# One GNN kernel: look-ups of source places split over two stages, an addend moved to TensorE, and a bias added by VectorE while it copies

## The chip, the cores and the metric

The kernel runs on one core of a Trainium2 chip. The metric is the device time of one execution in microseconds (us). Three executions of the kernel before took 6177.63, 6188.65 and 6192.43 us, with the median 6188.65 us. The engines are named as the profile names them: PE is TensorE (PEld is its weight load), DVE is VectorE, ACT is ScalarE, POOL is GpSimd, and SP is the engine that issues the plain DMAs. An engine's name with a q behind it is its instruction queue.

## The reference, cut to what matters

A graph of 50000 nodes and 25000 edges (sorted by destination) goes through four blocks, each added to its input and layer-normalised:

```python
x = _layernorm(x + L0(x))   # GraphSAGE mean: relu([x, mean of neighbours] @ W + b), row-normalised
x = _layernorm(x + L1(x))   # attention over edges
x = _layernorm(x + L2(x))   # two GCN convolutions with layer norms, then a projection
x = _layernorm(x + L3(x))   # two GAT layers with 4 heads, each followed by elu
```

The last line matters most here. A GAT layer computes `h = x @ W`, weighs the rows of the sources with a softmax over the edges of each destination, sums them by destination and adds a bias `b`. Self loops are added, so a node without incoming edges keeps its own row. `elu(p)` is written by the kernel as `min(exp(p), 1) + max(p, 0)`, which is elu + 1; a layer norm does not see the constant 1.

## The kernel before, in words

**Two halves.** Every node is put into one of two tables. The low half holds nodes that have incoming edges (in the order of the edge tiles), the high half holds the others. Each half has 198 tiles of 128 rows with 256 floats. All loops run over 99 pairs of tiles. The low half needs gathers of source rows by index; the high half needs only row-wise work, so its stages are laid beside stages of the low half or of the index work.

**How a stage is ordered.** A stage is a block in which each engine has its own program. `in_turn` writes it out: rounds r = 0, 1, 2, ...; a step listed as (lag, kind, f) runs in round r when r - lag has the parity `kind`, for the pair (r - lag) / 2. So each pair takes two rounds, and an even and an odd round alternate. Plain steps run in the order of the list. Steps that `yield` (they wait for their own earlier instruction) are advanced in turns behind them. Engines meet only at semaphores (`need`, `landed`, `freed`). At the end of a stage is a barrier of all engines.

**Rings.** Buffers are rings of 3 or 9 pairs; GpSimd's gathers run at most 9 pairs (`RG`) ahead of the engines.

**The stages that the change touches:**

1. `node_order` (L623): DVE and PE count nodes into bins (`bins`, L806 and L809; the list `order` is written by L824). Beside it GpSimd looks up `nodelo`, the node of each low slot (`hole`, L679, 198 look-ups of one column of 128 indices each). `LEAD = 99` of them come first; after a wait for `asked` at 3, which the list `order` gives, comes one loop over 99 pairs with two row gathers for the high half of SAGE (`sage.gather`, L989) and one more hole each. When all have landed, 198 scatters write `code` (L692), then two look-ups of `lastpos` (L696) and 198 look-ups of `srcpos`, the row of each edge's source (L700). PE, ACT and DVE meanwhile run the high half of SAGE (`HiSage`) and then, when that is stored, the high half of the two convolutions (`HiConvolutions`), whose loads on SP are L2174.
2. `sage_phase` (from L1703): GpSimd gathers four tiles for each pair (`rows` by `src`, `xlo` by `nodelo`); PE sums (L1763), transposes, and multiplies (L1777, L1780). This stage doesn't read `srcpos`. The next stage (`edge_scores`, look-ups L1957) does.
3. `first_gat_phase` (from L2701): the low half of the first GAT layer's sums together with the second layer's product; beside it `HiLastGat` (L1612) finishes the high half of the output. The steps of DVE before, with their lags: `lifts` 5, `joins` 3, `carries` 2, `hots` 0, and from the high half `weights` 7 and `ys` 3 (kind 1). The rows of the second layer (`po`, 2 x 264 columns of PSUM) are made by PE with a product of ones and the bias (L2787, bf16) followed by two products (L2789), and ACT copies them to `p2` (L2810). The high half's `ys` makes `exhi = min(exhi, 1) + abovehi` (L1668) and then `yhi = exhi - 1 + x3hi` (L1673), both on DVE. GpSimd has two gathers (L989) and two scatters of the high half (L1631) for each pair.

PSUM in this stage holds `pg` (2 banks), `pv` (1) and `po` (2).

The last stage (`last_gat_phase`) already does for its own half what the change does for the high half: PE adds `x3` and `above` with two products by the identity (L2943, L2944), and DVE makes `y` in one instruction (L3007) that reads the PSUM bank.

Of the kernel before, what the change touches and what calls it, by code (L numbers as in the profile page):

```python
# [9 lines left out]
ALU = mybir.AluOpType  # L10
ACT = mybir.ActivationFunctionType
# [35 lines left out]
NCHUNK = ETILES // CHUNK  # L47

# [573 lines left out]

def node_order(nc, a, g):  # L623

    LEAD = 99
    PARTS, PERBANK = 3, 50
    with Phase(nc) as ph:
# [30 lines left out]
        with nc.Block() as block:  # L658
# [12 lines left out]
            def _(pool):  # L671
# [13 lines left out]
                for m in range(PAIRS):  # L685
                    sage.gather(pool, m)
                    hole(LEAD + m)
                pool.wait_ge(held, ETILES * 16)
# [10 lines left out]
                for t in range(ETILES):  # L699
                    pool.indirect_dma_start(g["srcpos"][:, t:t + 1], None, g["code"],  # L700
                                            bass.IndirectOffsetOnAxis(g["src"][:, t:t + 1], 0), bounds_check=N - 1,
                                            oob_is_err=False).then_inc(srced, 16)
                pool.wait_ge(srced, (ETILES + 2) * 16)
# [908 lines left out]
class HiLastGat:  # L1612


    def __init__(self, ph, g):
        R, RG = 3, 9
        self.g, self.R, self.RG = g, R, RG
        row = [P, GT, D]
        self.passed = ph.sem("passed_hi")
        self.p, self.ex, self.above, self.x3 = ([ph.sb(f"{k}{s}", row) for s in range(R)] for k in ("phi", "exhi", "abovehi", "x3hi"))  # L1620
        self.y, self.o = ([ph.sb(f"{k}{s}", row) for s in range(RG)] for k in ("yhi", "ohi"))
        self.stat = Batches(ph, "hi")
        self.loaded, self.in_x3 = ph.ring("in_p", R), ph.ring("in_x3", R)
        self.scattered = ph.ring("scattered", RG)
        self.exped, self.lifted, self.added, self.made = (ph.sem(n + "_hi") for n in ("exped", "lifted", "added", "made"))
        self.ps, self.x3s = tiled(g["p2"], NQ), tiled(g["x3"], NQ)
# [10 lines left out]
    def on_sync(self, sp):  # L1637
        def loads(t):
            need(sp, self.exped, t, back=self.R)
            load(sp, self.ps, self.p, self.loaded, t, ETILES)  # L1640
            need(sp, self.added, t, back=self.R)
            load(sp, self.x3s, self.x3, self.in_x3, t, ETILES)
        return [(0, 1, loads)]

    def on_scalar(self, act):
        def elus(t):
            s = t.slot(self.R)
            landed(act, self.loaded, t, 16)
            need(act, self.added, t, back=self.R)
            act.activation(self.ex[s][:], self.p[s][:], ACT.Exp)  # L1650
            act.activation(self.above[s][:], self.p[s][:], ACT.Relu).then_inc(self.exped, 1)

        def stds(t):
            self.stat.roots(act, t, self.g["eps"][:])

        def outs(t):
            need(act, self.stat.weighed, t)
            freed(act, self.scattered, t, 16 * GT)
            self.stat.scaled(act, self.o[t.slot(self.RG)], self.y[t.slot(self.RG)], t).then_inc(self.made, 1)
        return [(12, 1, outs), (5, 1, stds), (2, 1, elus)]  # L1660

    def on_vector(self, dve, steps):
        R, stat = self.R, self.stat

        def ys(t):
            s, r = t.slot(R), t.slot(self.RG)
            need(dve, self.exped, t)
            dve.scalar_tensor_tensor(self.ex[s][:], self.ex[s][:], 1.0, self.above[s][:], ALU.min, ALU.add).then_inc(self.lifted, 1)  # L1668
            yield
# [11 lines left out]
        return [(7, 1, weights), (3, 1, ys)]  # L1681
# [21 lines left out]
def sage_phase(nc, a, g):  # L1703
# [4 lines left out]
    with Phase(nc) as ph:  # L1708
# [16 lines left out]
                                "normed", "added", "made", "marked"))  # L1725
        x1s, marks = tiled(g["x1"], NQ), tiled(g["marks"], NQ)
        with nc.Block() as block:
            @block.gpsimd
            def _(pool):
                pool.wait_ge(zeroed, 1)  # L1730
                for m in range(PAIRS):
# [6 lines left out]
                    gathers(pool, xlo[s], x, g["nodelo"], m, got_x[s])  # L1738

# [961 lines left out]
def first_gat_phase(nc, g):  # L2701
# [3 lines left out]
    with Phase(nc) as ph:  # L2705
# [30 lines left out]
        with nc.Block() as block:  # L2736
# [29 lines left out]
            def _(pe):  # L2766
# [16 lines left out]
                def products(t):  # L2783
                    need(pe, copied, t)
                    need(pe, rowed, t, back=1)
                    for j in range(GT):
                        pe.matmul(po[:, j, 0:CW], g["ones3"][:], g["b2"][:], start=True, stop=False)  # L2787
                        for c in range(2):
                            last = pe.matmul(po[:, j, 0:CW], vT[t.slot(R)][:, c, j, :], g["g2w"][:, c, :], start=False, stop=(c == 1))  # L2789
                    last.then_inc(product, 1)  # L2790
                in_turn(pe, [(6, 0, transposes), (8, 0, products), (1, 0, sums)])

            @block.scalar
            def _(act):
# [10 lines left out]

                def rows_(t):
                    need(act, product, t)
                    freed(act, out_p2, t, 16)
                    freed(act, out_sc, t, 16)
                    act.activation(p2[t.slot(R)][:], po[:, :, 0:CW], ACT.Copy).then_inc(rowed, 1)  # L2810
                in_turn(act, [(7, 0, copies), (9, 0, rows_), (4, 0, elus)] + hi.on_scalar(act))

            @block.vector
            def _(dve):
# [36 lines left out]

                def lifts(t):
# [4 lines left out]
                in_turn(dve, [(5, 0, lifts), (3, 0, joins), (2, 0, carries), (0, 0, hots)] + hi.on_vector(dve, steps), steps, links=(2, 1), rounds=3)  # L2857
# [185 lines left out]
```

## Time and profile before

| what | us |
|---|---|
| median of three executions | 6188.65 |
| the profiled execution: its own time | 6192.48 |
| the profiled execution: its span | 6190.8 |
| PE busy | 4553.6 (74%) |
| DVE busy | 4729.3 (76%) |
| ACT busy | 3154.2 (51%) |
| POOL busy | 3394.6 (55%) |
| mean granted clock of PE, as a share of full speed | 0.884 |

The span runs from the first to the last instruction of the profiled execution. Busy shares are means over stages that have different limits, so they say little about one stage. Index work in `node_order` and SAGE's high half run from about 260 to 1412 us, `sage_phase` from 1423 to 2037 us, and `first_gat_phase` from 4621 to 5275 us. In the rows, a time in front is the start from the beginning of the span; "x4" is four instructions in one row; square brackets hold the idle time of the engine just before and what ended it.

### The profile page before, as it was taken

The page shows a single profiled execution, that of the slowest core. Times are in us where ns is not written, and L with a number is a line of the kernel's source. Part 1 is how long each engine was busy: PE and PEld are TensorE (multiplying, and loading weights), DVE is VectorE, ACT ScalarE, POOL GpSimd, SP SyncE. Part 2 cuts the span into 40 slices and gives each one's busy share as a digit, 9 for nine tenths or more (in the row PEclk, how much of TensorE's full clock was granted, in tenths as well). Part 3 has the DMA queues.
Part 4 walks back from the last instruction along what each step waited for, and adds up shares of the span by engine and source line. Part 5 has one row for each costly group of instructions (what it writes and reads, how often), then busy time and mean ns, then how long its engine had stood idle before and what let it go on. Part 6 is the DMA issues. An engine that isn't in the chain of part 4 may idle for free. (4 is left out here: it accounts for less than half of the span.)

```text
span 6190.8 us, 108855 instructions
## 1 busy us (share of the span) xinstructions
PE 4553.6 (74%) x23950; PEld 3633.1 (59%) x23950; DVE 4729.3 (76%) x16303; ACT 3154.2 (51%) x6743; POOL 3394.6 (55%) x3190
## 2 busy tenths in 40 slices
PE   1528769977999699697777799996958888005776
PEld 1214447865777588576666688885745555004665
DVE  6927767866888688797988788887569998208887
ACT  0008866754666355255444455553738888003555
POOL 0277777776775660264433322223747775764776
PEclk6869989988999899799999899998979999557887
DMA  3005679633443677376666566665848887204665
GB/s 67 1 11 193 197 148 161 177 125 103 142 142 116 202 245 241 124 250 207 197 186 192 186 211 208 207 204 156 224 132 251 252 252 218 59 3 130 190 192 160
DMA packets 695304, 1030.99 MB, mean 167 GB/s; under 512 B 233289, under 2 KB 293147, under 8 KB 694974
## 3 DMA queue, kind: packets, MB, share of 16 engines
q1 hardware_dynamic: 561662, 766.68, 40.4%
q0 software_dynamic: 133312, 261.08, 15.8%
q14 instruction: 266, 2.18, 0.1%
q8 instruction: 64, 1.05, 0.1%
HBM read 608.15 MB, written 420.58 MB: 166 GB/s over the span
## 5 line engine op out<-in xcount | busy, mean ns | idle before, releaser
L989 POOL DMA_INDIRECT rows<-t_p,srcpos x396 | 436.2, 1102 | 256.4 <-POOLq L140 136.2
L989 POOL DMA_INDIRECT rows<-t_z,srcpos x198 | 200.9, 1015 | 542.9 <-PE pa L2542 437.0
L1957 POOL DMA_INDIRECT got<-t_scores,srcpos x396 | 420.7, 1062 | 127.5 <-issue 127.5
L989 POOL DMA_INDIRECT rows<-t_x,srcpos x198 | 197.8, 999 | 376.3 <-POOLq L140 276.3
L989 POOL DMA_INDIRECT rows<-t_xz,srcpos x198 | 199.8, 1009 | 337.5 <-PE pa L2382 257.9
L679 POOL DMA_INDIRECT nodelo<-t_holes,rankx x198 | 249.9, 1262 | 189.8 <-DMA t_holes<-holesT 129.8
L1032 DVE SCALAR_TENSOR_TENSOR aT<-aT,wside 128x2 f32<-128x2 f32 x1584 | 275.5, 216 | 45.4 <-ACT aT L1792 9.7
L1631 POOL DMA_INDIRECT out_dram<-ohi,order x198 | 217.3, 1098 | 144.0 <-ACT ohi L1608 92.9
L974 PE MATMUL bank<-ident,xs 128*128 128x128 f32 x792 | 127.1, 284 | 214.3 <-DMA xs<-in_x_dram,order 176.5
L982 PE MATMUL po<-w6T,aT 128*128 128x256 f32 x792 | 206.8, 406 | 77.2 <-DVE aT L1032 77.1
L2902 POOL DMA_INDIRECT out_dram<-o,nodelo x198 | 214.8, 1085 | 82.5 <-issue 52.0
L989 POOL DMA_INDIRECT rows<-in_x_dram,src x198 | 213.5, 1078 | 78.9 <-issue 58.5
L2789 PE MATMUL po<-g2w,vT 128*128 128x264 f32 x792 | 256.4, 451 | 0.0
L2943 PE MATMUL base<-x,ident 128*128 128x256 f32 x396 | 157.2, 485 | 130.5 <-ACT above L2955 127.4
L700 POOL DMA_INDIRECT srcpos<-t_code,src x198 | 217.6, 1099 | 63.2 <-issue 63.2
L692 POOL DMA_INDIRECT t_code<-lopos,nodelo x198 | 209.2, 1057 | 71.5 <-issue 68.8
L974 PEld LDWEIGHTS bank<-ident,xs 128*128 128x128 f32 x792 | 92.6, 143 | 264.4 <-DMA xs<-in_x_dram,order 204.4
L989 POOL DMA_INDIRECT xlo<-in_x_dram,nodelo x198 | 204.2, 1031 | 73.8 <-issue 61.1
L1122 ACT ACTIVATE xTs<-bank 128x512 f32<-128x512 f32 x99 | 56.9, 575 | 362.5 <-PE bank L974 362.5
L1957 POOL DMA_INDIRECT got<-t_marks,srcpos x198 | 201.9, 1020 | 64.2 <-issue 64.2
L989 POOL DMA_INDIRECT xs<-in_x_dram,order x198 | 198.8, 1004 | 60.4 <-issue 57.3
L1780 PE MATMUL po<-w,xT 128*128 128x256 f32 x792 | 229.0, 412 | 0.0
(592 smaller groups left out, 16518.0 us busy)
## 6 DMA issues: line engine op xcount, KB each, us to landing
t_x<-x SPq DMA_DIRECT2D x198, 256.0 KB
t_p<-p SPq DMA_DIRECT2D x198, 256.0 KB
phi<-t_p SPq DMA_DIRECT2D x198, 256.0 KB, 3.3
plo<-t_p SPq DMA_DIRECT2D x198, 256.0 KB
t_x<-x1s SPq DMA_DIRECT2D x99, 256.0 KB
t_xz<-x1s SPq DMA_DIRECT2D x99, 256.0 KB
xs<-t_x SPq DMA_DIRECT2D x99, 256.0 KB
t_z<-zhi SPq DMA_DIRECT2D x99, 256.0 KB
```

The source lines that it names most:

```text
L679: pool.indirect_dma_start(g["nodelo"][:, t:t + 1], None, g["holes"], bass.IndirectOffsetOnAxis(rankx[:, t:t + 1], 0), bounds_check=LO - 1, ...
L692: pool.indirect_dma_start(g["code"], bass.IndirectOffsetOnAxis(g["nodelo"][:, t:t + 1], 0), lopos[:, t:t + 1], None, bounds_check=N - 1, o ...
L700: pool.indirect_dma_start(g["srcpos"][:, t:t + 1], None, g["code"], bass.IndirectOffsetOnAxis(g["src"][:, t:t + 1], 0), bounds_check=N - 1 ...
L974: last = pe.transpose(bank[:, c, j, :], x[:, j, c * P:(c + 1) * P], ident[:])
L982: ins = pe.matmul(bank[:, j, 0:hi - lo], xT[:, c, j, :], w[:, c, lo:hi], start=first and c == 0, stop=(c == 1))
L989: pool.indirect_dma_start(out[:, j, :], None, table, bass.IndirectOffsetOnAxis(idx[:, m * GT + j:m * GT + j + 1], 0), bounds_check=table.s ...
L1032: last = dve.scalar_tensor_tensor(aT[:, :, j, c:c + 1], p[:, :, c:c + 1], w[:, turn.tile(j), side], aT[:, :, j, c:c + 1], ALU.mult, ALU.add)
L1631: pool.indirect_dma_start(self.g["out"], bass.IndirectOffsetOnAxis(self.g["order"][:, ETILES + m * GT + j:ETILES + m * GT + j + 1], 0), se ...
L1780: last = pe.matmul(po[:, j, :], part[s][:, c, j, :], g["w0"][:, 2 * k + c, :], start=False, stop=(k == 1 and c == 1))
L1957: pool.indirect_dma_start(got[:, t, :], None, src, bass.IndirectOffsetOnAxis(g["srcpos"][:, t:t + 1], 0), bounds_check=P * NQ - 1, oob_is_ ...
L2789: last = pe.matmul(po[:, j, 0:CW], vT[t.slot(R)][:, c, j, :], g["g2w"][:, c, :], start=False, stop=(c == 1))
L2902: pool.indirect_dma_start(g["out"], bass.IndirectOffsetOnAxis(g["nodelo"][:, m * GT + j:m * GT + j + 1], 0), o[m % RG][:, j, :], None, bou ...
```

## The change

- `node_order`: `LEAD` is 16 in place of 99, and the 83 holes that are left come after the loop of pairs. Of the 198 look-ups of `srcpos`, the first `EARLY = 60` stay where they were.
- `sage_phase`: GpSimd does the other 138 look-ups, one or two behind the gathers of each pair, and waits for them at the end of its program.
- `HiLastGat`: PE gets a step `bases` (lag 3), two identity products for each tile into three new PSUM banks; DVE's `ys` is one instruction that reads the bank (lag 4 in place of 3), and later steps move by one round.
- `first_gat_phase`: the product of ones and bias is gone; the step `rows_` leaves ACT, and is on DVE (lag 9, first in the odd round) one instruction that reads `po` and adds the bias `gb2`.

```diff
 def node_order(nc, a, g):
-    LEAD = 99
+    LEAD = 16
...
                 for m in range(PAIRS):
                     sage.gather(pool, m)
                     hole(LEAD + m)
+                for t in range(LEAD + PAIRS, ETILES):
+                    hole(t)
...
-                for t in range(ETILES):
-                    pool.indirect_dma_start(g["srcpos"][:, t:t + 1], None, g["code"], ...
-                pool.wait_ge(srced, (ETILES + 2) * 16)
+                for t in range(EARLY):
+                    source_place(pool, g, t, srced)
+                pool.wait_ge(srced, (EARLY + 2) * 16)
...
 class HiLastGat:
+        self.base = [ph.ps(f"basehi{s}", row) for s in range(R)]
...
-            need(sp, self.added, t, back=self.R)
+            need(sp, self.laid, t, back=self.R)
             load(sp, self.x3s, self.x3, self.in_x3, t, ETILES)
...
+        def bases(t):
+            s = t.slot(self.R)
+            need(pe, self.exped, t)
+            landed(pe, self.in_x3, t, 16)
+            need(pe, self.added, t, back=self.R)
+            for j in range(GT):
+                pe.matmul(self.base[s][:, j, :], ident[:], self.x3[s][:, j, :], start=True, stop=False)
+                last = pe.matmul(self.base[s][:, j, :], ident[:], self.above[s][:, j, :], start=False, stop=True)
+            last.then_inc(self.laid, 1)
+        return [(3, 1, bases)]
...
-        return [(12, 1, outs), (5, 1, stds), (2, 1, elus)]
+        return [(13, 1, outs), (6, 1, stds), (2, 1, elus)]
...
-            need(dve, self.exped, t)
-            dve.scalar_tensor_tensor(self.ex[s][:], self.ex[s][:], 1.0, self.above[s][:], ALU.min, ALU.add).then_inc(self.lifted, 1)
-            yield
-            need(dve, self.lifted, t)
-            landed(dve, self.in_x3, t, 16)
+            need(dve, self.laid, t)
             need(dve, self.made, t, back=self.RG)
-            dve.scalar_tensor_tensor(self.y[r][:], self.ex[s][:], -1.0, self.x3[s][:], ALU.add, ALU.add).then_inc(self.added, 1)
+            dve.scalar_tensor_tensor(self.y[r][:], self.ex[s][:], 1.0, self.base[s][:], ALU.min, ALU.add).then_inc(self.added, 1)
...
-        return [(7, 1, weights), (3, 1, ys)]
+        return [(8, 1, weights), (4, 1, ys)]
...
 def sage_phase(nc, a, g):
                     gathers(pool, xlo[s], x, g["nodelo"], m, got_x[s])
+                    for t in range(EARLY + m * (ETILES - EARLY) // PAIRS, EARLY + (m + 1) * (ETILES - EARLY) // PAIRS):
+                        source_place(pool, g, t, srced)
+                pool.wait_ge(srced, (ETILES - EARLY) * 16)
...
 def first_gat_phase(nc, g):
-                        pe.matmul(po[:, j, 0:CW], g["ones3"][:], g["b2"][:], start=True, stop=False)
                         for c in range(2):
-                            last = pe.matmul(po[:, j, 0:CW], vT[t.slot(R)][:, c, j, :], g["g2w"][:, c, :], start=False, stop=(c == 1))
+                            last = pe.matmul(po[:, j, 0:CW], vT[t.slot(R)][:, c, j, :], g["g2w"][:, c, :], start=(c == 0), stop=(c == 1))
...
-                in_turn(pe, [(6, 0, transposes), (8, 0, products), (1, 0, sums)])
+                in_turn(pe, [(6, 0, transposes), (8, 0, products), (1, 0, sums)] + hi.on_tensor(pe))
...
-                    act.activation(p2[t.slot(R)][:], po[:, :, 0:CW], ACT.Copy).then_inc(rowed, 1)
-                in_turn(act, [(7, 0, copies), (9, 0, rows_), (4, 0, elus)] + hi.on_scalar(act))
+                in_turn(act, [(7, 0, copies), (4, 0, elus)] + hi.on_scalar(act))
...
+                def rows_(t):
+                    need(dve, product, t)
+                    freed(dve, out_p2, t, 16)
+                    freed(dve, out_sc, t, 16)
+                    dve.tensor_tensor(p2[t.slot(R)][:], po[:, :, 0:CW], g["gb2"][:].rearrange("p (a c) -> p a c", a=1).to_broadcast([P, GT, CW]),
+                                      ALU.add).then_inc(rowed, 1)
...
-                in_turn(dve, [(5, 0, lifts), (3, 0, joins), (2, 0, carries), (0, 0, hots)] + hi.on_vector(dve, steps), steps, links=(2, 1), rounds=3)
+                in_turn(dve, [(9, 0, rows_), (5, 0, lifts), (3, 0, joins), (2, 0, carries), (0, 0, hots)] + hi.on_vector(dve, steps), steps, links=(2, 1), rounds=3)
```

## Rows read from the trace of the kernel before

**Rows 1.** Windows: stretch, its length, busy time of each engine (instructions), clock, DMA share, GB/s
```profile
442.00:839.00 397.00, 312.33 (x1359) 191.44 (x1360) 292.62 (x1500) 321.79 (x954) 304.91 (x297) 0.98 0.58 188
900.00:1117.00 217.00, 198.18 (x1064) 169.50 (x1062) 172.88 (x529) 154.15 (x311) 161.87 (x153) 1.00 0.99 159
1131.00:1352.00 221.00, 216.29 (x1185) 188.68 (x1183) 197.52 (x597) 173.58 (x350) 171.78 (x153) 1.00 0.50 175
1431.00:1850.00 419.00, 400.83 (x2105) 318.76 (x2105) 345.29 (x1708) 279.15 (x760) 324.81 (x310) 0.97 0.48 141
4640.00:5250.00 610.00, 489.93 (x2126) 339.17 (x2127) 583.59 (x1522) 503.43 (x866) 420.28 (x372) 0.92 0.81 246
```

**Rows 2.** Timeline, start of the look-ups: start, length, engine, line, operation
```profile
263.74 0.37 DVE L824 CAST order<-orders 128x396 int32<-128x396 f32 x1
...
268.00 4.08 POOL L679 DMA_INDIRECT nodelo<-t_holes,rankx  x1 [129.78 <-DMA t_holes<-holesT]
...
336.37 3.06 POOL L679 DMA_INDIRECT nodelo<-t_holes,rankx  x1 [0.30 <-issue]
...
339.74 1.00 POOL L679 DMA_INDIRECT nodelo<-t_holes,rankx  x1 [0.30 <-issue]
```

**Rows 3.** Timeline, last gather of SAGE's high half, and first load of the convolutions
```profile
834.86 1.00 POOL L989 DMA_INDIRECT xs<-in_x_dram,order  x1 [0.30 <-issue]
...
837.72 0.66 PE L974 MATMUL bank<-ident,xs 128*128 128x128 f32 x4 [1.39 <-DMA xs<-in_x_dram,order]
...
874.30 1.76 SPq L2174 DMA_DIRECT2D xs<-t_x  x4
```

**Rows 4.** Timeline, end of the node stage and start of the next
```profile
1351.78 0.69 DVE L1355 TENSOR_TENSOR t<-t,yhi 128x512 f32<-128x512 f32 x1 [0.69 <-ACT t L1309]
...
1410.87 1.00 POOL L700 DMA_INDIRECT srcpos<-t_code,src  x1 [0.31 <-issue]
1422.75 0.07 DVE L1827 MEMSET sc<- 128x16 f32 x1 [70.27 <-PEq L140]
```

**Rows 5.** Timeline, end of the SAGE stage
```profile
1981.22 0.99 POOL L989 DMA_INDIRECT xlo<-in_x_dram,nodelo  x1 [0.30 <-issue]
...
2014.93 1.05 PE L1763 MATMUL pa<-hot,rows 128*128 128x128 f32 x8
...
2038.33 1.05 POOL L1954 DMA_INDIRECT lasts<-t_marks,lastpos  x1 [56.11 <-POOLq L140]
```

**Rows 6.** Timeline of DVE over one pair of the first GAT stage
```profile
4965.42 0.75 DVE L1001 BATCH_NORM_STATS2 st_hi<-yhi 128x6 f32<-128x256 f32 x2
...
4967.09 0.68 DVE L2847 TENSOR_TENSOR m<-plo,own 128x512 f32<-128x512 f32 x1
4967.81 0.69 DVE L2850 TENSOR_TENSOR u<-m,ag 128x512 f32<-128x512 f32 x1
...
4969.87 0.68 DVE L1668 SCALAR_TENSOR_TENSOR exhi<-exhi,abovehi 128x512 f32<-128x512 f32 x1
4970.47 0.48 DVE L2839 SCALAR_TENSOR_TENSOR ag<-ag,wlane,pg 128x256 f32<-128x256 f32 x1
4970.86 0.69 DVE L1673 SCALAR_TENSOR_TENSOR yhi<-exhi,x3hi 128x512 f32<-128x512 f32 x1
4971.59 0.75 DVE L1001 BATCH_NORM_STATS2 st_hi<-yhi 128x6 f32<-128x256 f32 x2
```

**Rows 7.** Timeline of PE: bias product, and one pair's identity products in the last stage
```profile
4967.81 0.28 PE L2787 MATMUL po<-b,ones 3*128 3x264 bf16 x1
...
5922.48 0.69 PE L2943 MATMUL base<-x,ident 128*128 128x256 f32 x2 [1.49 <-ACT above L2955]
...
5924.33 0.67 PE L2932 MATMUL pg<-rows,hot 128*128 128x256 f32 x2
```

**Rows 8.** Groups by line: DVE instructions that read PSUM (count, busy us, mean ns, idle before)
```profile
L2696 DVE TENSOR_TENSOR p<-po,gb 128x512 f32<-128x512 f32 x99 | 67.4, 681 | 0.0
L3007 DVE SCALAR_TENSOR_TENSOR y<-ex,base 128x512 f32<-128x512 f32 x99 | 66.6, 673 | 8.3 <-PE base L2944 8.3
```

More of the change, by code:

```diff
@@ L47 @@
 NCHUNK = ETILES // CHUNK
+EARLY = 60
 def build(nc, a, out):
@@ L620, in _, with source_place @@
                 link(last_)
+def source_place(pool, g, t, sem):
+    pool.indirect_dma_start(g["srcpos"][:, t:t + 1], None, g["code"], bass.IndirectOffsetOnAxis(g["src"][:, t:t + 1], 0),
+                            bounds_check=N - 1, oob_is_err=False).then_inc(sem, 16)
 def node_order(nc, a, g):
-    LEAD = 99
+    LEAD = 16
     PARTS, PERBANK = 3, 50
@@ L698, in _ @@
                                             oob_is_err=False).then_inc(srced, 16)
-                for t in range(ETILES):
-                    pool.indirect_dma_start(g["srcpos"][:, t:t + 1], None, g["code"],
-                                            bass.IndirectOffsetOnAxis(g["src"][:, t:t + 1], 0), bounds_check=N - 1,
-                                            oob_is_err=False).then_inc(srced, 16)
-                pool.wait_ge(srced, (ETILES + 2) * 16)
+                for t in range(EARLY):
+                    source_place(pool, g, t, srced)
+                pool.wait_ge(srced, (EARLY + 2) * 16)
             @block.tensor
@@ L1624, in __init__ @@
         self.scattered = ph.ring("scattered", RG)
-        self.exped, self.lifted, self.added, self.made = (ph.sem(n + "_hi") for n in ("exped", "lifted", "added", "made"))
+        self.exped, self.laid, self.added, self.made = (ph.sem(n + "_hi") for n in ("exped", "laid", "added", "made"))
+        self.base = [ph.ps(f"basehi{s}", row) for s in range(R)]
         self.ps, self.x3s = tiled(g["p2"], NQ), tiled(g["x3"], NQ)
@@ L1640, in loads, with on_tensor @@
             load(sp, self.ps, self.p, self.loaded, t, ETILES)
-            need(sp, self.added, t, back=self.R)
+            need(sp, self.laid, t, back=self.R)
             load(sp, self.x3s, self.x3, self.in_x3, t, ETILES)
         return [(0, 1, loads)]
+    def on_tensor(self, pe):
+        ident = self.g["ident"]
+        def bases(t):
[8 more added lines that the diff above has]
+        return [(3, 1, bases)]
     def on_scalar(self, act):
@@ L1725, in sage_phase @@
                                 "normed", "added", "made", "marked"))
+        srced = ph.sem("srced")
         x1s, marks = tiled(g["x1"], NQ), tiled(g["marks"], NQ)
```

4 lines of the change are left out of this document (removed).

## The prediction

> **What bounds the kernel now.** I read the view of busy time by stretches first, because the busy shares of the whole span (PE 74%, DVE 76%) average stages with different limits. It shows five stretches that matter here [rows 1]. While SAGE's high half runs (442 to 839 us), no compute engine is full: ACT is busy 322 of 397 us, and GpSimd issues 297 indirect DMAs in 397 us, one every 1.34 us. Such a row is about 1.0 us long with 0.30 us of issue behind it, so GpSimd sets the pace. While the convolutions run, TensorE is full: 198 of 217 us beside the scatters of `code` and 216 of 221 us beside the look-ups of `srcpos`. In the SAGE stage proper (1431 to 1850) TensorE is busy 401 of 419 us, and GpSimd issues 310 DMAs, one every 1.352 us. Four for each pair make 5.4 us, a little less than TensorE's pair, so GpSimd runs ahead until its ring is full. In the first GAT stage (4640 to 5250) DVE is busy 584 of 610 us, 96%, and sets the pace alone.
>
> Then I read the ends of the stages, where a bound shows as what came last. The convolutions' last DVE instruction starts at 1351.78, but GpSimd looks up sources until 1410.87, and the next stage opens at 1422.75, 11.9 us later [rows 4]. So 59 us of that stage belong to GpSimd alone. The SAGE stage ends the other way: the last gather starts at 1981.22, TensorE sums that pair only at 2014.93, and 23.4 us later the next stage issues its first look-up [rows 5].
>
> **The change, part 1: `LEAD` and the look-ups in the node stage.** The first hole starts at 268.00 and takes 4.08 us. As long as the bins run, one start every 3.37 us follows (336.37 to 339.74); after them it is 1.30 [rows 2]. The gathers wait for `order`, which is written at 263.74 [rows 2], so it is the 99 holes that hold them until 442. With 16 holes they can start at 268.0 + 4.4 + 15 x 3.37 = 323 us. Five DMAs still run at the slow pace, and the other 292 at 1.337 us [rows 1] take 390 us: the last gather starts at about 729, not 834.86 [rows 3], 106 us earlier. The 83 holes behind take 108 us, so the scatters start at about 838 as before: GpSimd gains nothing, but the high half does. The convolutions' loads follow the last gather by 39.4 us (834.86 to 874.30) [rows 3] and start at 768.
>
> The convolutions then lie beside the scatters for 34 us more. Their pace there is 1064 matmuls in 217 us, 4.90 per us, against 1185 in 221 us, 5.36 [rows 1]; that gives back 34 x 0.086 = 3 us. They end at 1352 - 106 + 3 = 1249. GpSimd has 62 look-ups behind the scatters in place of 200; beside the convolutions one costs 221 / 153 = 1.44 us [rows 1], so it is done at about 1128 + 90 = 1218 and is covered by the convolutions. The cover goes if they end before that. The wait behind the last work I take as 13 us (11.9 [rows 4], and a 256 KB store in place of a look-up). The next stage opens at 1262, **161 us earlier**.
>
> **Part 2: the 138 look-ups in the SAGE stage.** They stand in GpSimd's queue between one pair's gathers and the next. A pair then costs GpSimd 5.39 DMAs x 1.352 = 7.3 us, more than TensorE's 401 / 419 of a stage whose pair takes under 6. So GpSimd becomes the bound, and the ring no longer fills. After 8 us of memsets (1422.75 to 1431) [rows 1, 4] come 534 DMAs, the last two of them look-ups; the last gather starts 531 x 1.352 = 718 us later, at 1988. It lands in 2.9 us (834.86 to 837.72) [rows 3], and the drain of 23.4 us [rows 5] ends at 2014. Before it was 2038.33, so parts 1 and 2 together give **-24 us**: almost all that is won in one stage is paid back in the next. The price of one look-up decides it. Its ends are the 1.30 us of an undisturbed one [rows 2] and the 1.44 us beside the convolutions: -27 and +47 us on the stage. I take 1.352, measured in this very stage.
>
> Why GpSimd is stretched: under the bins a hole took 3.06 us and at once 1.00 when they were over [rows 2]. The Trainium skill, GPSIMD Engine Reference, section 1 (Specifications), says that GpSimd's SBUF interfaces are shared with VectorE and contend with its 2-port modes and with instructions that have two SBUF inputs. By that rule the number of slow look-ups at the start stays the same, whoever they serve, and the trace's 3.37 agrees that they are held. In the SAGE stage it would keep the look-ups above 1.30.
>
> **Part 3: DVE in the first GAT stage.** One pair of DVE runs from 4965.42 to 4971.59, 6.17 us [rows 6]. What counts is start to start, since rows overlap. Removed: `exhi` (L1668), 4969.87 to 4970.47, 0.60. `y` stays one instruction of 512 columns; with a PSUM operand it is 673 ns long in the last stage [rows 8], against 0.69 us here, so it costs the same 0.60. Added: the copy with the bias, 528 columns from PSUM. Its nearest row is 681 ns for 512 columns with the same operands [rows 8], so I take 0.60 + 0.02 = 0.62. So far the sum is +0.02. The order of the round gives something: `u` no longer follows `m` at once (0.72 becomes 0.60), since `y` comes between them, and the moments no longer follow `y` at once (0.73 becomes 0.60), since `u` does. On the other side the second `ag` now follows the first closely, about +0.05 (its row is 0.48 long, and only `own` is between). Sum: -0.60 + 0.62 - 0.12 - 0.13 + 0.05 = -0.18 us, x 99 = -18; one more round of drain costs 3. **-15 us.** Ends: -25 (both stalls gone and no new one) and +7 (below, TensorE).
>
> A rule speaks against this step. The Trainium skill, VectorE: DVE Perf Modes, section on the TRN2 errata, gives a fixed 120 cycles for an instruction that reads PSUM and 58 for one from SBUF at 0.96 GHz. By it the two PSUM reads would cost 2 x 62 cycles = 0.13 us a pair, an estimate of 13 us, and the step would bring -2 instead of -15. The rows disagree: 673 and 681 ns with PSUM against 680 to 690 without.
>
> **Part 4: TensorE and ACT there.** Eight identity passes took 5922.48 to 5924.33, 1.85 us with one gap [rows 7]; two bias products of 0.28 each go [rows 7]. By busy rows a pair is 490 / 98 = 5.0 us now and 5.0 + 1.85 - 0.56 = 6.3 after, which would pass DVE's 5.99. But those ends are modelled: counted by the pace of the convolutions, 28 matmuls at 221 / 1185 = 0.187 us are 5.2 us [rows 1]. I take the lower, because that pace is one of a full queue. Hence TensorE is covered by DVE with some 0.7 us; it costs nothing, and if the cover is gone the pair is 6.24, +7 us in all against now. ACT loses one copy a pair and was not full (503 of 610). GpSimd: 4 DMAs x (420 / 372 + 0.30) = 5.7 us a pair, under 5.99, but next in line [rows 1]. SP's load of `x3` is released by `laid`, a round earlier.
>
> **The sum.** -24 - 15 = -39. The profiled execution took 6192.5 us, so 6153.5; it lies 3.8 above the median of the runs, 6188.65, and against that median the forecast is **6150 us**, 0.6% faster. About 0.3%, 19 us, is what a measurement of this kernel can tell from no change.
>
> **Rivals.**
> (a) *The moved look-ups cost what they do beside the convolutions.* All 531 at 1.44: +47 us, so 6150 + 47 = 6197, no change. For it: a look-up of `srcpos` was 1.44 there. Against: gathers in the SAGE stage at 1.352, with DVE less dense after the change. 0.15.
> (b) *Slower: TensorE's clock in the GAT stage.* The granted clock there is 0.92 [rows 1], so about 16% of the time at 1.2 GHz, now hidden by TensorE's slack. A pair at 1.2 GHz would take 2 x 5.3 = 10.6 us; 16 pairs x (10.6 - 6.0) = 74 us, 6224. It decides from about 8% of the time at the lower clock, a mean of 0.96. Against: the convolutions show 1.00 with an engine as full as this one will be. The Trainium skill, TensorE: Matmul & The Clock Gate, Part 1, says the clock follows how busy the array was; the trace agrees, 1.00 at 98% busy and 0.92 at 80%. 0.10.
> (c) *The convolutions don't start earlier*, because something besides the holes holds them. The stage ends at 1352 + 13, and the total is 6150 + 103 = 6253. Against: `order` at 263.74. 0.04.
> (d) *TensorE bounds the GAT pair at 6.24:* 6150 + 22 = 6172. 0.08.
> (e) *Better:* look-ups at 1.30 and no new stall of `ag`: 6150 - 27 - 10 = 6113. 0.10.
> The forecast has 0.53.
>
> **Numbers.** Most of (a), 0.10, is within 0.3% of 6188.65, and so are (d), 0.06, and the near edge of the forecast, 0.06: same 0.22. Slower are (b) and (c), less a part of (b) in which only a few pairs are hit: 0.12. Faster is the rest, 0.66. The range takes in (e) and (a) and leaves out (b) and (c): 6113 to 6202.
>
> **What would show it.** Right: the node stage opens the next near 1262 and convolutions end after GpSimd; in the SAGE stage GpSimd waits for nothing and TensorE idles for gathers; the next stage opens near 2014; DVE's GAT pair is 6.0 us, with TensorE's clock at 0.97 or more. Wrong: a look-up pace over 1.42, a GAT pair over 6.2 with DVE waiting for `base` or `pg`, or convolutions that end near 1352.

## The result, and the profile after

The changed kernel takes 6124.71 us (median of 4 runs, 6120.66 to 6129.79) against 6187.85 of the kernel before beside it: a ratio of 0.9896, 95% interval 0.9883 to 0.9908. That is 63 us, 1.0% faster; 39 were forecast. The profiled execution has a span of 6118.9 us.

Where the time went is read from the first DVE instruction of each stage, a memset. The columns are the profiled executions of the two kernels and the forecast:

| stage opens, or length | before | after | forecast |
|---|---|---|---|
| SAGE stage opens | 1422.75 | 1235.06 | 1262 |
| look-ups behind it open | 2037.6 | 1979.6 | 2014 |
| SAGE stage, length | 614.9 | 744.5 | 752 |
| first GAT stage, length | 659.1 | 652.9 | 644 |
| whole span | 6190.8 | 6118.9 | 6152 |

So of the 72 us between the two profiled spans 58 come from the split of the look-ups and 6 from the GAT stage. The other 8 lie in stages that the change doesn't touch (the first GCN stage 6, the edge scores in front of the first GAT stage 4, the attention stage and the last GAT stage -1.5 and -2.6, the rest small), and the medians are only 63 apart: that is what one execution can differ from another.

The busy time by stretches, after; the stretches answer to [rows 1], with the convolutions in three pieces (before, beside and behind the scatters of `code`):

```profile
345.00:725.00 380.00, 306.63 (x1349) 189.91 (x1350) 292.41 (x1491) 317.40 (x943) 293.13 (x286) 0.99 0.58 193
765.00:865.00 100.00, 95.68 (x526) 83.57 (x526) 87.52 (x272) 76.66 (x155) 76.59 (x70) 1.00 0.60 161
870.00:1070.00 200.00, 194.32 (x1060) 169.25 (x1061) 175.18 (x532) 153.96 (x311) 150.06 (x136) 1.00 0.99 174
1070.00:1200.00 130.00, 128.20 (x702) 111.69 (x700) 117.19 (x359) 102.76 (x208) 96.30 (x87) 1.00 0.74 172
1250.00:1670.00 420.00, 354.46 (x1735) 269.68 (x1734) 287.81 (x1412) 232.76 (x628) 324.31 (x315) 0.95 0.36 109
...
4570.00:5180.00 610.00, 537.28 (x2732) 441.97 (x2732) 584.65 (x1527) 453.06 (x772) 437.66 (x372) 1.00 0.82 247
```

Three things are to be seen. In the SAGE stage TensorE is busy 354 of 420 us where it had 401 of 419, while GpSimd issues a DMA every 1.33 us (315 in 420): GpSimd has become the bound. In the GAT stage DVE is as full as before (585 of 610), and TensorE's clock is 1.00 where it was 0.92. Beside the scatters the convolutions run at 5.30 matmuls per us (1060 in 200), not 4.90.

The timeline at the ends of the node stage and of the SAGE stage answers to [rows 3 to 5]:

```profile
322.71 3.06 POOL L997 DMA_INDIRECT xs<-in_x_dram,order  x1 [0.30 <-issue]
...
725.52 1.00 POOL L997 DMA_INDIRECT xs<-in_x_dram,order  x1 [0.30 <-issue]
...
752.25 3.66 SPq L2197 DMA_DIRECT2D xs<-t_x  x8
...
1212.62 0.69 DVE L1363 TENSOR_TENSOR t<-t,yhi 128x512 f32<-128x512 f32 x1 [0.70 <-ACT t L1317]
...
1226.20 1.00 POOL L627 DMA_INDIRECT srcpos<-t_code,src  x1 [0.30 <-issue]
1235.06 0.07 DVE L1850 MEMSET sc<- 128x16 f32 x1 [21.76 <-PEq L142]
...
1243.04 1.00 POOL L997 DMA_INDIRECT rows<-in_x_dram,src  x1 [15.84 <-DVE rows L1854]
...
1957.03 0.99 POOL L627 DMA_INDIRECT srcpos<-t_code,src  x1 [0.30 <-issue]
1980.36 1.06 POOL L1977 DMA_INDIRECT lasts<-t_marks,lastpos  x1 [22.34 <-issue]
```

The gathers start at 322.71 and end at 725.52, both within 4 us of the forecast (323 and 729). In this trace the node stage is still ended by GpSimd, at 1226.20, 13.6 us behind the convolutions' last DVE instruction: the forecast had it the other way round. It is not always so. Seven of the runs below have the same node stage (experiments 1 and 4 to 8, with the two of experiment 6); in three of them (4, 5 and the first of 6) the convolutions end last, as in the trace of experiment 5, where GpSimd's last look-up starts at 1226.83:

```profile
1238.69 0.69 DVE L1363 TENSOR_TENSOR t<-t,yhi 128x512 f32<-128x512 f32 x1 [0.69 <-ACT t L1317]
1242.98 0.07 DVE L1850 MEMSET sc<- 128x16 f32 x1 [3.60 <-PEq L142]
```

One pair of DVE in the first GAT stage, to be laid beside [rows 6]:

```profile
4752.36 0.25 DVE L1015 BATCH_NORM_AGGREGATE mv_hi<-st_hi 128x2 f32<-128x6 f32 x2 [0.15 <-DVE st_hi L1009]
4752.61 0.69 DVE L2841 TENSOR_TENSOR rows<-rows,alpha 128x512 f32<-128x512 f32 x1
4753.22 0.48 DVE L2843 TENSOR_SCALAR hot<-iota,slot 128x128 f32<-128x128 f32 x2
4753.61 0.47 DVE L2850 SCALAR_TENSOR_TENSOR ag<-ag,wlane,pg 128x256 f32<-128x256 f32 x1
4754.01 0.16 DVE L2852 TENSOR_SCALAR own<-pg 128x8 f32<-128x8 f32 x1
4754.22 0.48 DVE L2855 SCALAR_TENSOR_TENSOR ag<-ag,wlane,pg 128x256 f32<-128x256 f32 x1
4754.62 0.70 DVE L2872 TENSOR_TENSOR p<-po,gb 128x528 f32<-128x528 f32 x1
4755.24 0.68 DVE L2879 SCALAR_TENSOR_TENSOR v<-ex,above 128x512 f32<-128x512 f32 x1
4755.84 0.68 DVE L2863 TENSOR_TENSOR m<-plo,own 128x512 f32<-128x512 f32 x1
4756.44 0.68 DVE L1692 SCALAR_TENSOR_TENSOR yhi<-exhi,basehi 128x512 f32<-128x512 f32 x1
4757.03 0.68 DVE L2866 TENSOR_TENSOR u<-m,ag 128x512 f32<-128x512 f32 x1
4757.64 0.74 DVE L1009 BATCH_NORM_STATS2 st_hi<-yhi 128x6 f32<-128x256 f32 x2
4758.53 0.25 DVE L1015 BATCH_NORM_AGGREGATE mv_hi<-st_hi 128x2 f32<-128x6 f32 x2 [0.15 <-DVE st_hi L1009]
4758.79 0.69 DVE L2841 TENSOR_TENSOR rows<-rows,alpha 128x512 f32<-128x512 f32 x1
```

From one product of `rows` to the next are 6.18 us, against the 6.17 of [rows 6]. The new row (L2872) takes 0.62 as forecast. `m` to `y` takes 0.60 and `u` to the moments 0.61, so both old stalls (0.72 and 0.73) are gone. Two new ones have come: `own` to the second `ag` takes 0.21 where `own` to the next instruction took 0.07, and the aggregation to the product of `rows` takes 0.25 to 0.26 where its successor followed after 0.17. Nothing is left of the gain in this pair.

This pair is one of the loop. `in_turn` writes the first 18 pairs out one after the other (two times 9) and puts the others into a loop of 9 pairs per iteration. In the part that is written out the same instructions stand in the same order, but `own` to `ag` takes 0.11 and the aggregation to `rows` 0.16:

```profile
4635.63 0.15 DVE L2852 TENSOR_SCALAR own<-pg 128x8 f32<-128x8 f32 x1
4635.74 0.48 DVE L2855 SCALAR_TENSOR_TENSOR ag<-ag,wlane,pg 128x256 f32<-128x256 f32 x1
...
4640.05 0.25 DVE L1015 BATCH_NORM_AGGREGATE mv_hi<-st_hi 128x2 f32<-128x6 f32 x2
4640.21 0.66 DVE L2841 TENSOR_TENSOR rows<-rows,alpha 128x512 f32<-128x512 f32 x1
```

Counted from product of `rows` to product of `rows`:

| pairs | before | after |
|---|---|---|
| 6th to 18th, written out, us a pair | 6.23 | 6.03 |
| 18th to 99th, nearly all in the loop, us a pair | 6.28 | 6.30 |

So the forecast gain is there in full where the code is written out, and none of it in the loop.

### The profile page after: what moved, and what is told of

Same layout as the page of the kernel before. It is cut to its first block and busy times, and to the rows that moved or that the text cites. A ratio compares the mean times of both kernels' runs of the same rounds, so it can differ in the third digit from the quotient of the medians.

```text
span 6118.9 us, 110026 instructions
## 1 busy us (share of the span) xinstructions
PE 4626.8 (76%) x24544; PEld 3743.7 (61%) x24544; DVE 4732.0 (77%) x16303; ACT 3105.5 (51%) x6644; POOL 3410.7 (56%) x3190
## 5 line engine op out<-in xcount | busy, mean ns | idle before, releaser
L997 POOL DMA_INDIRECT rows<-t_p,srcpos x396 | 458.5, 1158 | 255.8 <-POOLq L142 135.8
L627 POOL DMA_INDIRECT srcpos<-t_code,src x198 | 205.0, 1035 | 60.4 <-issue 59.5
L1009 DVE BATCH_NORM_STATS2 st_lo<-y 128x6 f32<-128x256 f32 x594 | 221.5, 414 | 3.4
L2404 PE MATMUL pa<-hot,rows 128*128 128x128 f32 x792 | 170.2, 299 | 71.2 <-DVE hot L2454 31.5
L1119 PE MATMUL bank<-w,xTs 128*128 128x256 f32 x792 | 223.9, 405 | 0.0
L990 PE MATMUL po<-w1T,aT 128*128 128x256 f32 x792 | 199.0, 394 | 30.7 <-DVE aT L1040 30.2
```

The costliest lines, as they stand in the source:

```text
L990: ins = pe.matmul(bank[:, j, 0:hi - lo], xT[:, c, j, :], w[:, c, lo:hi], start=first and c == 0, stop=(c == 1))
L997: pool.indirect_dma_start(out[:, j, :], None, table, bass.IndirectOffsetOnAxis(idx[:, m * GT + j:m * GT + j + 1], 0), bounds_check=table.s ...
L1009: last = dve.bn_stats(st[:, j, :], y[:, j, :])
L1119: last = pe.matmul(self.po[s][:, j, :], self.xT[s][:, c, j, :], g["w0"][:, c, :], start=False, stop=(c == 1))
```

## The experiments

Each was timed against the kernel before on the same chip in several rounds. Ratios are compared, since the kernel before itself had medians between 6185 and 6195 us.

**1. The split alone.** Only `LEAD`, the early holes and the two loops of look-ups, with the GAT stage of before.

```diff
-    LEAD = 99
+    LEAD = 16
```

> The kernel before with the split of the look-ups and LEAD = 16 alone, the GAT stage as before. Theory A (the two parts are independent, and nearly all comes from the look-ups): node stage opens the next near 1235, SAGE stage 745 us, GAT stage 659 us; total 58 us under the kernel before, about 6130. Rival B (the 6 us that the first GCN stage and the 4 us that the edge scores lost belong to the change, by some other route): total nearer to 6125 or 6140.

Measured: 6137.0 us, ratio 0.9907 (0.9892 to 0.9922), 57 us faster: theory A, 58. The split is nearly the whole change. The first GCN stage took 559 us here (564 before), but 558 to 567 in the runs below that have the changed kernel's program up to there, so its 6 us are no more than executions differ by, and nothing speaks for rival B.

**2. The GAT stage alone.** Both edits of the first GAT stage, with the look-ups of before.

```diff
-                in_turn(act, [(7, 0, copies), (9, 0, rows_), (4, 0, elus)] + hi.on_scalar(act))
+                in_turn(act, [(7, 0, copies), (4, 0, elus)] + hi.on_scalar(act))
```

> The kernel before with both edits of the GAT stage alone (identity products for the high half, row copy with bias on DVE). Theory A: DVE's pair goes from about 6.20 to 6.18 only, as its two new waits take back what the order gave; GAT stage 653 against 659 us, total 6 us less, 6182, within 0.2%. Rival B (as predicted, -15): 6173.

Measured: 6186.5 us, ratio 0.9991 (0.9981 to 1.0001). That is theory A (a ratio of 0.999), not the 15 us of the prediction (0.9976), and its GAT stage takes 653 us as forecast by A. The two ratios multiply to 0.9898, and the whole change is 0.9896: no effect of one part on the other is seen. By itself the edit of the GAT stage can hardly be told from nothing.

**3. The row copy on DVE, without the identity products.** The kernel before with `rows_` on DVE and the bias product gone, while DVE still makes `exhi` and adds `x3hi` itself.

```diff
-                in_turn(dve, [(5, 0, lifts), (3, 0, joins), ...
+                in_turn(dve, [(9, 0, rows_), (5, 0, lifts), (3, 0, joins), ...
```

> The kernel before with the row copy and bias on DVE alone, no product for it; the high half as before. Theory A (DVE is the bound and the copy costs it 0.62 us a pair): GAT stage 659 + 61 = 720 us, total about 6249, 1% slower. Rival B (the copy fills gaps of DVE, or the dropped bias products matter): under 30 us more, below 6218.

Measured: 6244.5 us, ratio 1.0074 (1.0058 to 1.0089), 51 us slower: near theory A (6249), far from B. A full DVE pays nearly the whole row: a pair of the loop takes 6.86 us against 6.28, so 0.59 of the 0.62; the stage is 52 us longer (711 against 659), as its drain is 4 us shorter. TensorE's clock in this stage fell to 0.87 with its busy share at 67%, where it was 0.92 at 80% [rows 1] and is 1.00 at 87% in the changed kernel.

**4. The identity products, without the row copy on DVE.** The changed kernel with the bias product and the copy on ScalarE as before.

```diff
+                        pe.matmul(po[:, j, 0:CW], g["ones3"][:], g["b2"][:], start=True, stop=False)
...
+                in_turn(act, [(7, 0, copies), (9, 0, rows_), (4, 0, elus)] + hi.on_scalar(act))
```

> The changed kernel with one step undone: ACT copies the second layer's rows again, and TensorE makes the bias with its product of ones; the high half's identity products stay. DVE's GAT pair loses 0.62 us (6.18 to 5.56). Theory A (TensorE is next: 1.3 sums, 0.5 transposes, 2 x 1.30 products with the bias, 1.75 identity products, 6.15 us a pair): the GAT stage keeps its 653 us, total as the changed kernel, 6120 to 6128. Rival B (GpSimd with 5.7 us is next, TensorE overlaps better than its rows say): 0.45 us a pair less, GAT stage 610 us, total about 6080.

Measured: 6180.0 us, ratio 0.9981 (0.9971 to 0.999), by the ratios 53 us slower than the changed kernel. Both theories fell. The timeline of DVE in its GAT stage shows why; the second and third of these rows come back once in every 9 pairs:

```profile
4729.27 0.25 DVE L1015 BATCH_NORM_AGGREGATE mv_hi<-st_hi 128x2 f32<-128x6 f32 x2 [0.15 <-DVE st_hi L1009]
4734.12 0.69 DVE L2848 TENSOR_TENSOR rows<-rows,alpha 128x512 f32<-128x512 f32 x1 [4.60 <-issue]
...
4737.55 0.48 DVE L2857 SCALAR_TENSOR_TENSOR ag<-ag,wlane,pg 128x256 f32<-128x256 f32 x1 [2.35 <-issue]
```

Between two such stops a pair takes 5.95 to 6.10 us, less than the 6.30 of the changed kernel's loop. At a stop DVE stands still for 3.8 to 4.8 us and again for 1.2 to 2.6, and "issue" says that the profile shows nothing that it waits for. The gathers of the rows that it multiplies had been issued 46 to 52 us before. TensorE then idles 5.6 us for want of DVE, and takes its next sums at half its clock (1.19 us for what took 0.59):

```profile
4726.97 0.59 PE L2796 MATMUL pg<-rows,hot 128*128 128x256 f32 x2
...
4738.77 1.19 PE L2796 MATMUL pg<-rows,hot 128*128 128x256 f32 x2 [5.61 <-DVE ag L2862]
```

There are eight such stops. Nine pairs are one iteration of the loop (18 rounds), and DVE's loop turns back eight times: each stop stands right behind the branch of DVE's sequencer (at 4729.41 for the rows above). The view of DMA queues has one more trace of it, the packets that carry instructions, here from 4650 to 5150 of the changed kernel and then of this one:

```profile
q14 instruction: 10, 0.08, 0.1%
```

```profile
q14 instruction: 44, 0.36, 0.2%
```

That looks as if the loop body of an engine were fetched anew in each iteration. The next runs ask of which engine, and why.

**5. TensorE's program made longer.** The changed kernel with two tiny matmuls for each pair, whose results are overwritten.

```diff
                     for j in range(GT):
+                        pe.matmul(po[:, j, 0:8], g["ones3"][:], g["b2"][:, 0:8], start=True, stop=True)
```

> The changed kernel with two more matmuls for each pair in the first GAT stage, of 3 x 8 bf16 into po, which the products then overwrite. They cost TensorE some 0.1 us a pair, which its 0.7 us of slack hides, but they make its program of a round as long as that of the kernel with the rows on ScalarE. Theory A (TensorE's loop body of 9 pairs no longer stays resident and is fetched again in each of its iterations): DVE and PE stand still for 4 to 6 us once every 9 pairs, the profile counts some 40 more packets on the instruction queue (265 become about 305), the stage is 30 to 45 us longer and the kernel takes 6155 to 6170. Theory B (TensorE was full there, and that alone made the stalls): nothing of this, 6122 to 6130.

Measured: 6129.1 us, ratio 0.9891 (0.9875 to 0.9908), the changed kernel's; 265 packets over the span, no stops. Theory A fell.

**6. TensorE's program made shorter.** The kernel of experiment 4 with the identity products over both row tiles at once.

```diff
-            for j in range(GT):
-                pe.matmul(self.base[s][:, j, :], ident[:], self.x3[s][:, j, :], start=True, stop=False)
-                last = pe.matmul(self.base[s][:, j, :], ident[:], self.above[s][:, j, :], start=False, stop=True)
-            last.then_inc(self.laid, 1)
+            flat = [k[s][:].rearrange("p j c -> p (j c)") for k in (self.base, self.x3, self.above)]
+            pe.matmul(flat[0], ident[:], flat[1], start=True, stop=False)
+            pe.matmul(flat[0], ident[:], flat[2], start=False, stop=True).then_inc(self.laid, 1)
```

> As the kernel with the rows on ScalarE and the bias product, but the identity products of the high half take both row tiles at once (512 columns): 2 in place of 4 a pair, the same columns. TensorE's program becomes shorter than in the changed kernel. Theory A (program length): no stall every 9 pairs, about 265 instruction packets, TensorE bounds the pair at 5.8 to 5.95 us against 6.23, and the kernel takes 6090 to 6105. Theory B (a full TensorE stalls by itself): stalls stay, 6165 to 6185.

Measured: 6173.9 us, ratio 0.9963 (0.9949 to 0.9977); the stops stay, with 307 packets over the span. TensorE's program length is out. This is theory B's number, a full TensorE that stalls by itself, which stands until the next experiment. The same edit on the changed kernel:

> The changed kernel with the identity products two row tiles at a time and nothing else. Theory A: DVE bounds the pair at 6.18, its wait of 0.54 us every 9 pairs is not TensorE's, and nothing changes: 6120 to 6129. Theory B (TensorE's round is on the path through base or pg): up to 15 us faster, 6110.

Measured: 6131.6 us, ratio 0.9896 (0.988 to 0.9913), the changed kernel's ratio. Theory A: TensorE isn't on the path there.

**7. DVE's loop moved.** What the kernel of experiment 4 and the first of experiment 6 share, and no kernel without stops so far, is DVE's program: with the row copy gone from it, its loop in this stage lies 25 instructions earlier and is shorter (279 instead of 299, counted in the compiled program). So the kernel of experiment 4 was given 32 memsets of one column each ahead of that loop.

```diff
+                for k in range(32):
+                    dve.memset(blank[:, k:k + 1], 0.0)
```

> The kernel with the rows on ScalarE and the bias product (6180 us), with 32 small memsets on DVE ahead of its loop in the first GAT stage (128 x 1 each, into a tile that nobody reads) and nothing else. TensorE's work is unchanged. Theory A (DVE fetches its loop body again in each iteration of 9 pairs, because of where in DVE's program the loop lies, 25 instructions earlier than in the changed kernel): the memsets move it, the 40 more packets on the instruction queue (306 against 265) go, the stops of 4 to 5 us every 9 pairs go with them, TensorE's clock is 1.00, a pair takes 6.03 as between the stops now, and the kernel takes 6100 to 6120, faster than the changed one by up to 20. Theory B (a full TensorE brings the stops): 306 packets and 6180 again.

Measured: 6107.0 us (6105.22 to 6108.29), ratio 0.9868 (0.9852 to 0.9885). Theory A holds in each of its numbers: 266 packets over the span, and no stop over 0.6 us where the loop turns back. Its GAT stage takes 632 us, with the memsets, where experiment 4 took 699: 8.3 us less for each of the eight stops. It beats both kernels, the changed one by about 17 us (0.9868 against 0.9896; the intervals just touch, and the stages are 632 and 653 us). Its windows show TensorE full without a gap at its full clock, 748 matmuls in 150 us, or 6.02 us for the 30 of a pair. So a full TensorE does not stall by itself, and theory B is out. DVE now waits for it (for `basehi`, 20.9 us in 500):

```profile
4900.00:5050.00 150.00, 150.00 (x748) 118.46 (x748) 137.42 (x367) 130.33 (x224) 111.15 (x102) 1.00 0.87 263
```

**8. The same in another stage.** The trace shows such stops elsewhere too, in every kernel. These are DVE's waits in the first GCN stage (2880 to 3420) of the changed one:

```profile
DVE own L2453 <- issue: 28.9, 8, 4.6
DVE t L2474 <- PE po L990: 13.9, 22, 2.1
DVE add L2461 <- issue: 11.9, 8, 2.2
```

```diff
+                for k in range(72):
+                    dve.memset(blank[:, k:k + 1], 0.0)
```

> As the one before, and 72 such memsets ahead of DVE's loop in the first GCN stage (with 88 in place of 32 in the GAT stage, so that its loop lies as there by multiples of 128 instructions). In that stage the changed kernel has 50 packets on the instruction queue and DVE stops for some 5 us in each of 8 iterations (41 us in all), after which TensorE runs a round at half its clock. Theory A: there too packets (50 become about 10) and stops go; the stage, 558 us, takes 40 to 60 less, and the kernel 6045 to 6080. Theory B (those stops have another cause): the stage stays at 555 to 565, and the kernel takes what the one before takes, or 6180.

Measured: 6103.6 us, ratio 0.9865 (0.9849 to 0.9881), no different from experiment 7. Its GAT stage has no stops, but in the GCN stage the 47 packets (2950 to 3400) stay, as many as in the changed kernel. The second stop of an iteration (L2461) is no longer listed, the first is:

```profile
DVE own L2457 <- issue: 30.6, 18, 4.2
```

The stage takes 551 us instead of 558, 2 of them for the memsets; in the other runs, without them, it took 558 to 568. Theory A is wrong for this loop, which has 357 instructions against 279 to 299: this shift doesn't cure it. No run tries other places or a shorter body.

The traces of all the kernels sort DVE's loops in the same way. Three of them, of 384 instructions (SAGE), 357 (first GCN stage) and 398 (second), bring 5 or 6 instruction packets in every iteration of every trace, with a stop of 2.9 to 4.9 us near its start. The others, of at most 314, bring 0 or 1, and the loop of 279 instructions is alone in doing either, according to its place.

**9. The lead without the split.** `LEAD` 16, all 198 look-ups in the node stage.

```diff
-                for t in range(EARLY):
+                for t in range(ETILES):
```

> The changed kernel with LEAD 16, but all 198 look-ups of srcpos in the node stage as before, none in the SAGE stage. Theory A (GpSimd ends the node stage, whatever the lead): its queue holds as many DMAs as before, so the next stage opens at 1410 to 1425 and the SAGE stage takes 615 again: 6124 + 188 - 130 = 6182, 6170 to 6190. Theory B (the lead alone carries the gain): 6140 or less.

Measured: 6186.7 us, ratio 0.9988 (0.9978 to 0.9998). Theory A. The convolutions end at 1243.4 (1242.71 and 0.69) and GpSimd looks up until 1404.69; the next stage opens at 1416.6 and takes 614.7:

```profile
1242.71 0.69 DVE L1363 TENSOR_TENSOR t<-t,yhi 128x512 f32<-128x512 f32 x1 [0.70 <-ACT t L1317]
```

```profile
1404.69 0.99 POOL L627 DMA_INDIRECT srcpos<-t_code,src  x1 [0.30 <-issue]
```

**10. The split without the lead.** `LEAD` 99, 60 and 138 look-ups.

> The changed kernel with the look-ups split, but LEAD 99 as before. Theory A: the convolutions end near 1350 and the next stage opens at about 1364 (before: 1423), while the SAGE stage still takes 744 in place of 615: 6124 + 129 = 6253, slower than before by 1%. Theory B (fewer look-ups beside the convolutions make them faster by over 20 us, or the SAGE stage is longer for another reason): under 6230.

Measured: 6250.1 us, ratio 1.0098 (1.0081 to 1.0115), slower than before by 1%. Theory A. The next stage opens at 1352 (1364 expected), 4.3 us behind the convolutions' last DVE instruction (1347.83), and its length is 743.9, the changed kernel's within 1 us. The lead alone gives 0.1%, some 7 us, and the split alone costs 60; together they give 57.

**11. Another split point.**

```diff
-EARLY = 60
+EARLY = 100
```

> The changed kernel with 100 look-ups of srcpos in the node stage and 98 in the SAGE stage (60 and 138). Theory A (GpSimd ends both stages, each DMA at 1.30 us beside either): 40 x 1.30 = 52 us move from the SAGE stage to the node stage and cancel, 6120 to 6132. Theory B (look-ups beside the convolutions are dearer, 1.44): 6 us slower and over.

Measured: 6134.7 us, ratio 0.9909 (0.9893 to 0.9926), which the interval doesn't tell from 0.9896. The traces do, a little: GpSimd ends at 1282.62 instead of 1226.20, 56.4 us for 40 look-ups, or 1.41 each; the SAGE stage is 52.3 us shorter, 1.31 each. A look-up is dearer beside the convolutions, as theory B had it, which makes 4 us. The stage behind SAGE opens 7.5 us later; the other 3.4 are a longer wait behind the last look-up (12.3 us in place of 8.9), which has no cause here.

## Why the prediction was right, and where its sizes were off

The way and the mechanism of the main part, the look-ups, were right. Of the surplus, 27 us come from the opening of the SAGE stage and 7 from its length; the GAT stage gave 9 less than forecast, and 8 came from stages of which the forecast said nothing.

**Parts 1 and 2, forecast -24, measured -58.** The mechanism is shown from both sides (experiments 1, 9, 10): the holes hold the gathers, the look-ups end the stage, and only both edits together free the convolutions. Two terms of the node stage were mis-sized, and most of the surplus of the result over the forecast is theirs.

The node stage: 1235 instead of 1262. "The convolutions' loads follow the last gather by 39.4 us" was 26.7 (725.52 to 752.25), and 26 to 28 in every run with `LEAD` 16; with `LEAD` 99 it is 37 to 39. I had carried it over as a constant: 13 us, and the last gather is 3.5 earlier than forecast. Before, the drain ran beside the scatters of `code`, and now it doesn't; that this is the cause is argued from the times, not tested. The wait behind the last work was taken as 13 us; it is 8.9 to 10 behind GpSimd's last look-up in the kernels with this node stage, and 4.3 behind the convolutions' last DVE instruction where that comes last (experiments 4, 5, 10 and the first of 6).

What the convolutions took is in part the chance of one trace: 460 us from first load to last DVE instruction (477 before; 481 forecast), but 455 to 486 in the eight traces with this node stage. Their pace beside the scatters (900 to 1100 us) was 962 to 1073 matmuls per 200 us in these eight, with DMA at 0.95 to 1.01 of its engines' time. That DMA sets the pace there is argued, and why it varies is open. So they end between 1207 and 1239, GpSimd's queue at 1225 to 1232 (1218 forecast), and the next stage opens at 1235 to 1244, whichever is last. "It is covered by the convolutions" was true in three of the eight and not in the profiled execution of the changed kernel.

The SAGE stage: 744.5 instead of 752. Its 534 DMAs took 1957.03 - 1243.04 = 714 us, 1.34 each; 1.352 was forecast. Rival (a), 1.44, is out here; rival (e), 1.30 for each DMA, too, though the look-ups alone come near it (1.31 by experiment 11).

**Part 3, forecast -15, measured -6 in the stage.** All removed and added rows had their forecast length, and the order of the round gave what it should: where the code is written out a pair is 0.20 us shorter than before (-0.18 forecast), and `own` to the second `ag` costs the 0.05 more that were put in (0.12 after 0.07). The step that failed is to take a sum for one order of instructions as good for the loop. There the second `ag` comes 0.21 behind `own` (+0.14 against before, of which 0.05 was put in), and the aggregation's successor costs 0.09 that I had not looked for, since the product of `rows` took the place of `v` behind it. Together 0.18 a pair: the whole gain. The seven traces with this order and no stops show both forms with the same times.

What differs between the two forms is in the records of DVE's sequencer. In the loop it runs register operations between the instructions (100 in 57 us, against 14 in 53 us of the part that is written out), and the trace has one of them just in front of each of the two late instructions. The kernel before has as many in its loop, but with a long instruction in front of them at these places. That they are what `ag` and `rows` wait for is argued from these records; no run takes them out.

Of the 6 us that remain, 3 come from the first 18 pairs, 5 from the drain behind the last product, where I had put +3, and the loop gives 2 back.

The Trainium skill, VectorE: DVE Perf Modes, in its section on the TRN2 errata, would by its figures, 120 cycles and 58, have the two PSUM reads cost 2 x 62 cycles more, which is an estimate. The trace disagrees still: `y` from PSUM has a mean of 665 ns here, against 688 for the `y` from SBUF that it replaces.

**Part 4, forecast 0, measured 0.** TensorE's pair has slack in the changed kernel (437 us busy in 500). Rival (b), the clock, went the other way: 1.00, with TensorE busier than before; it is in experiment 4 that a stop of DVE brings the half clock with it. Rival (d) would have been right in its mechanism with the bias product kept and the copy on ScalarE: TensorE bounds experiment 7, at 6.02. Rival (c) is out by the row at 322.71; experiment 10, where the convolutions do start late, took 6250 us, near its 6253.

The other 8 us of the total lie in stages that weren't changed. I have no cause for them, and the same stages vary by as much among the runs here (the first GCN stage: 558 in the changed kernel, 563 in experiment 7 and 567 in experiment 5, whose programs up to there are the same).

## What to carry to other kernels

When two edits each remove one of two things that end a stage, cost them together: one alone gave -7 us and the other +60 here, and both -57. A drain or a wait measured beside other traffic isn't a constant; look at what ran beside it. Read a pair's gaps in the loop, and again where the code is written out, before crediting an order of instructions with them. When a loop stops right behind its branch with nothing awaited, and instruction packets come at each iteration, try to move the loop of the engine that stops before believing anything about the edit that seemed to cause it: 32 memsets turned a version 53 us behind the changed kernel into one 17 us ahead of it. It is a trial and not a cure, for the loop of experiment 8 didn't answer to it.

## What the runs showed that was not expected

- Instruction fetch can decide a kernel. A DVE loop body that is fetched again cost 5 to 7 us of DVE in each iteration of 9 pairs, over 8 us with the half clock of TensorE behind it, 67 us in one stage. That it is fetching is read from the packets (44 instruction packets in 500 us against 11) and from where the stops stand. The same 279 instructions brought neither when they lay 32 further on. How many stay, and at what boundaries, no run here settles; loops of 357, 384 and 398 were fetched again in every trace.
- One order of DVE instructions took 6.03 us a pair written out and 6.30 in a loop, where the order before took 6.23 and 6.28.
- TensorE's granted clock in the first GAT stage was 0.87 at 67% busy, 0.92 at 80%, 1.00 at 87% and at 100%. The busy share alone doesn't give it: it was 0.99 at 81% in SAGE's high half, 0.95 at 84% in the SAGE stage, and 0.95 at 93% in experiment 4, with its stops. The identity products cost nothing there; how much of that is owed to the clock isn't shown.
- An indirect DMA of 128 indices cost 1.31 us in the SAGE stage and 1.41 beside the convolutions, both with 0.30 of issue. The median look-up takes 1.30 in either place, so the difference lies in a few long ones.
- A DVE instruction that reads PSUM was not slower than one that reads SBUF (665 ns against 688).
